# A gated cross-attention and mixture-of-experts kernel: a turn's order rearranged, evictions and a layer norm handed from VectorE to ScalarE

## The chip, the cores and the metric

The kernel runs on one core of one Trainium2 chip. A core has five engines with a queue of instructions each: TensorE (PE; matrix multiplications and transposes into PSUM), VectorE (DVE), ScalarE (ACT), GpSimd (POOL) and SyncE (SP, which here only issues DMAs). They run side by side and wait for each other on semaphores. The metric is the time of one execution on the device in microseconds, lower is better; the number to compare is the median of several runs.

## What is computed

64 batches of 128 tokens with 256 features. A gated cross attention with 16 heads of 16 features is followed by a gated mixture of 8 experts, of which each token takes its two best. Everything is float32.

```python
def attention(x, ctx, mask):                    # x, ctx: (64, 128, 256)
    q = split_heads(x @ Wq + bq)
    k, v = split_heads(ctx @ Wkv + bkv)         # first and second half of the columns
    w = softmax(q @ k.T / 4 + mask)             # 16 heads of 128 x 128 for each batch
    return (w @ v) @ Wp + bp

def experts(x):
    probs = softmax((x @ Wg + bg) / 5)
    gates = the two largest of 8, divided by their sum + 1e-9, else 0
    return sum over e of gates[e] * (gelu(x @ W1[e] + b1[e]) @ W2[e] + b2[e])

x = x + tanh(g_xattn) * attention(layernorm(x), ctx, mask)
x = x + tanh(g_ffn) * experts(layernorm(x))
```

## The kernel before, in words

**Two phases.** The first computes the attention, adds it to x, applies the second layer norm, picks each token's experts and scatters the token's row to its two experts' lists in memory (`routed_rows`). The second goes through 71 tiles of 256 listed rows. The change is in the first phase alone.

**Turns and slots.** The first phase takes the 64 batches in 16 groups of G = 4. Its loop `for t in TURNS` is written out on every engine. A turn has 8 slots w (`UNITS`), two for each batch of group t. In one turn three groups are in work: group t in its attention, group t + 1 ("next", `ahead`) in its projections, group t - 2 ("tail") in its second layer norm and router. Nothing but the order of the code in each engine's loop decides what an engine does next; an engine that waits on a semaphore holds up all that stands behind.

**A slot on TensorE.** `scores` runs 16 small matmuls for half the heads of one batch (L1011, into `psS`) interleaved with 16 that form transposed scores of the half batch 5 slots earlier (L1018, into `psT`). It waits until VectorE has taken the row maxima of the slot before (`row_max`, L718, semaphore `nm_rdy`), since there is one `psS`. After it come, in even slots, `max_transposed` (L1041), in odd slots `values_weighted` (L1032) and `project` (L1049, the output projection), and beside these one or two jobs of groups t + 1 and t - 2: transposes of context and x (`ctx_transposed` L1062, `x_transposed` L1069, `x1_transposed` L1076), keys (L1083), queries (L1090), values (L1099), router (L1108) and ranks (L1116 to L1121). These jobs share the two banks of `psW` in turn, in the order of the table `W_PLAN`: job n waits until job n - 2 has been evicted (`bank_free`). `psA` is shared by `max_transposed` and `project`, so the former waits for `residual` (`x1_rdy`).

**VectorE** takes in each slot the row maxima, then in even slots `turned` (L724, L726: transposes what `values_weighted` made, and takes reciprocals), `statistics2` (L749) and `normalize` (L731, L736; `project` waits for it), in odd slots `residual` (L743, which waits for `project` of the same slot). In slots 0 and 1 come `moments2` (L754), `statistics` and `moments` of the next group's x (L760, L765) and `normal_x1` (L780), in slot 3 `logits_out`, in slot 4 `two_best`, in slot 5 `gates`, in slots 6 and 7 `values_out` (L770, which adds the value bias), `ranks_out` and `destinations`.

**ScalarE** exponentiates (`exps`, L592), copies the transposed maxima out (`max_out`, L597) and evicts transposes, keys and queries. **GpSimd** computes the layer norms' roots (`root`), normalises x (`normal_x`, L498), adds a bias (`add_bias`), and issues the scatters (`scatter`, 8 a turn). **SyncE** issues all other DMAs: x and context of coming groups into one buffer each (`xg`, `cg`), keys and queries through `strips` (L362, 8 + 8 DMAs), and the negated maxima through `less_max` (L354, 4 DMAs after each even slot's `max_out`). `load_x` (L347) waits until TensorE has transposed the group before.

## Time and profile before

| | |
|---|---|
| median of 3 runs | 1156.29 us (1151.97 to 1157.41) |
| the profiled execution | 1153.46 us, of which its span 1151.2 us |
| busy over the span | PE 88%, DVE 73%, POOL 50%, ACT 46% |
| granted TensorE clock, mean | 0.947 |
| first phase, to the last router result | 0 to 668 us |
| second phase | 668 to 1151 us |

The rows further down come from one execution under the hardware profiler. Line numbers with L are those of the code above. The start of slot 0's row maxima marks a turn here: turn 0 starts at 38.1 us, turn 1 at 66.4, turn 2 at 101.7, turn 15 at 586.8; turns 2 to 14 repeat one pattern.

### The profile page before, as it was taken

Reading aid. Unit: us, or ns where it says so; the run is one execution under the profiler, and the core shown is the slowest. Engines: PE = TensorE matmul, PEld = TensorE weight load, DVE = VectorE, ACT = ScalarE, POOL = GpSimd, SP = SyncE. Lnnn points to the kernel's source line nnn. Section 1 sums busy time; section 2 is a strip of 40 time slices with the busy share of each in tenths; the row PEclk is TensorE's granted clock in tenths of the full one; section 3 lists DMA queues with packets and bytes.
Section 4 is the critical chain, followed back from the end, with each engine's and each line's share of the span. In section 5 each row is a group of like instructions: output and inputs, shape, how many; then the busy total and the mean of one; then the engine's idle time right before and its main releaser. Section 6 shows DMA issues by size and latency. Waiting matters only on the chain.

```text
span 1151.2 us, 32415 instructions
## 1 busy us (share of the span) xinstructions
PE 1017.2 (88%) x11436; PEld 862.7 (75%) x11437; DVE 841.0 (73%) x2126; ACT 530.6 (46%) x1021; POOL 573.1 (50%) x447
## 2 busy tenths in 40 slices
PE   3889999899988998899988608999999999999994
PEld 1566766666666766666667408999999999999994
DVE  0357777777778777877786446888888888888883
ACT  1234444344434444334433015666666666666661
POOL 7223165546545465335624231665565565555564
PEclk9889999999999999999986558999999999999997
DMA  5445443554345443444254142555555555555553
GB/s 135 101 99 133 93 133 115 148 149 123 117 138 152 112 123 115 110 130 113 89 149 167 38 152 55 93 90 83 91 90 84 90 90 82 91 94 80 89 85 38
DMA packets 115394, 122.55 MB, mean 106 GB/s; under 512 B 22112, under 2 KB 100704, under 8 KB 115296
## 3 DMA queue, kind: packets, MB, share of 16 engines
q1 hardware_dynamic: 82784, 82.84, 27.1%
q0 software_dynamic: 26592, 36.46, 18.5%
q10 hardware_dynamic: 5920, 1.90, 0.7%
q8 instruction: 68, 1.11, 0.4%
q14 instruction: 30, 0.25, 0.1%
HBM read 56.25 MB, written 47.60 MB: 90 GB/s over the span
## 4 chain that ended last, share of the span: by engine, by line
PE 66%; DVE 21%; SPq 4%; issue 3%; DMA 3%; POOL 2%; ACT 1%; POOLq 0%; DVEq 0%
PE psX L1189 17%; PE psP L1203 16%; PE psX L1011 5%; PE psP L1049 5%; DVE nm L718 4%; PE psW L1090 4%; PE psP L1032 4%; PE psW L1083 3%; PE psW L1108 3%; PE psW L1174 3%; SPq L362 2%; PE psW L1099 2%; DMA out<-y,xt 2%; DVE xr L743 2%; DVE rows L780 2%
## 5 line engine op out<-in xcount | busy, mean ns | idle before, releaser
L556 POOL DMA_INDIRECT out<-y,xt x142 | 253.5, 1785 | 214.2 <-DMA out<-y,xt 132.9
L592 ACT ACTIVATE pT<-psX 128x1024 f32<-128x1024 f32 x128 | 131.1, 1024 | 220.7 <-PE psX L1018 215.6
L678 ACT ACTIVATE hT<-psX,b1s 128x256 f32<-128x256 f32 x284 | 138.3, 487 | 163.4 <-PE psX L1189 163.4
L718 DVE TENSOR_REDUCE nm<-psX 128x8 f32<-128x1024 f32 x128 | 155.7, 1216 | 57.5 <-PE psX L1011 57.4
L1011 PEld LDWEIGHTS psX<-k_a,q_a 17*128 17x128 f32 x2048 | 127.7, 190 | 75.7 <-issue 42.4
L1011 PE MATMUL psX<-k_a,q_a 17*128 17x128 f32 x2048 | 152.0, 287 | 33.1 <-DVE nm L718 22.8
L1189 PE MATMUL psX<-xe_hi,w1s_hi 128*128 128x256 f32 x568 | 164.1, 289 | 3.5 <-DVE xe_lo L924 3.3
L1203 PE MATMUL psP<-w_hi,h_hi 128*128 x568 | 164.7, 290 | 0.0
L1189 PE MATMUL psX<-xe_lo,w1s_hi 128*128 128x256 f32 x568 | 162.3, 286 | 0.0
L1189 PE MATMUL psX<-xe_hi,w1s_lo 128*128 128x256 f32 x568 | 162.2, 286 | 0.0
L1203 PE MATMUL psP<-w_hi,h_lo 128*128 x568 | 158.9, 280 | 0.0
L1203 PE MATMUL psP<-w_lo,h_hi 128*128 x568 | 158.8, 280 | 0.0
L1018 PE MATMUL psX<-q_a,k_a 18*128 18x128 f32 x2048 | 154.6, 291 | 0.9 <-ACT pT L592 0.9
L514 POOL DMA_INDIRECT routed_rows<-rows,dest_no x128 | 126.1, 985 | 40.0 <-issue 36.8
L679 ACT ACTIVATE h_hi<-psX,b1s 128x256 fp32r<-128x256 f32 x284 | 139.2, 490 | 0.0
L489 POOL TENSOR_SCALAR var_eps<-mv 128x4 f32<-128x4 f32 x32 | 7.3, 228 | 262.4 <-DVE mv L754 218.7
L1018 PEld LDWEIGHTS psX<-q_a,k_a 18*128 18x128 f32 x2048 | 129.5, 193 | 3.0 <-issue 2.0
L1189 PEld LDWEIGHTS psX<-xe_hi,w1s_hi 128*128 128x128 f32 x568 | 109.9, 194 | 5.6 <-ACT h_hi L679 2.0
L1189 PEld LDWEIGHTS psX<-xe_hi,w1s_lo 128*128 128x128 f32 x568 | 110.3, 194 | 0.0
L1189 PEld LDWEIGHTS psX<-xe_lo,w1s_hi 128*128 128x128 f32 x568 | 110.2, 194 | 0.0
L1203 PEld LDWEIGHTS psP<-w_lo,h_hi 128*128 128x128 f32 x568 | 107.2, 189 | 0.0
L1203 PEld LDWEIGHTS psP<-w_hi,h_hi 128*128 128x128 f32 x568 | 107.2, 189 | 0.0
(148 smaller groups left out, 2084.5 us busy)
## 6 DMA issues: line engine op xcount, KB each, us to landing
xt<-routed_rows SPq DMA_DIRECT2D x71, 272.0 KB, 2.9
cg<-in_ctx SPq DMA_DIRECT2D x16, 512.0 KB, 5.2
xg<-in_x SPq DMA_DIRECT2D x16, 512.0 KB
k_a<-k_d SPq DMA_DIRECT2D x128, 64.0 KB
q_a<-q_d SPq DMA_DIRECT2D x128, 64.0 KB, 2.6
xr<-in_x SPq DMA_DIRECT2D x16, 512.0 KB, 4.1
out<-xr SPq DMA_DIRECT2D x16, 512.0 KB, 3.8
q_a<-m_sb SPq DMA_DIRECT2D x256, 2.0 KB
```

The source lines that it names most:

```text
L514: pool.indirect_dma_start(x_rows, bass.IndirectOffsetOnAxis(ap=dest_no[:, g % 2, k, b:b + 1], axis=0), rows[:, g % 2, b, :], None).then_in ...
L556: pool.indirect_dma_start(out, bass.IndirectOffsetOnAxis(ap=xt[:, k, a_, ID:ID + 1].bitcast(U32), axis=0), y[:, k % 2, a_, :], None, compu ...
L592: act.activation(pT[:, s % 3].rearrange("p i j k -> p (i j k)"), psT.rearrange("p i n -> p (i n)"), ACT.Exp).then_inc(p_rdy, 1)
L678: act.activation(hT[:, m], h, ACT.Gelu, bias=b1s[:, k % 2, m:m + 1])
L679: ins = act.activation(h_hi[:, k % 2, m], h, ACT.Gelu, bias=b1s[:, k % 2, m:m + 1])
L718: dve.tensor_reduce(nm[:, n % 2, 0:NH].rearrange("p (j i) -> p i j", i=STRIPS)[:, 2 * hf:2 * (hf + 1)], psS.rearrange("p i (j k) -> p i j ...
L1011: ins = pe.matmul(psS[:, i, j * P:(j + 1) * P], q_a[row:row + DH + 1, g % 2, j, at], k_a[row:row + DH + 1, g % 2, j, at], start=True, stop ...
L1018: ins = pe.matmul(psT[:, i, j * P:(j + 1) * P], k_a[row:row + DH + 2, gs % 2, j, at], q_a[row:row + DH + 2, gs % 2, j, at], start=True, st ...
L1032: ins = pe.matmul(psO[ROWS * i:ROWS * (i + 1), j * P:(j + 1) * P], v_a[:, g % 2, b, QUADS * i + j], pT[:, (2 * n + i // 2) % 3, i % 2, j], ...
L1049: ins = pe.matmul(psA[:, 0:D], aT[:, n % 2, c], wp[:, c], start=(c == 0), stop=(c == KC - 1))
L1189: ins = pe.matmul(bank[2 * s + q][:, (m % 2) * TR:(m % 2 + 1) * TR], w[:, s, c, m * P:(m + 1) * P], xs[:, s, c], start=(c == 0 and n == 0) ...
L1203: ins = pe.matmul(psP[:, k % 2, a * D:(a + 1) * D], hs[:, k % 2, m, a * P:(a + 1) * P], w[:, bass.ds(e, 1), m].rearrange("p e n -> p (e n) ...
```

## The change

- **Order of a turn.** The context of group t + 2 ("after") is transposed and evicted in slot 7 of turn t. Keys 0 and x transpose 0 of group t + 1 are in slot 0, x transpose 1 in slot 1, keys 1 in slot 2, queries 0 and values 0 in slot 4, queries 1 in slot 5, values 1 in slot 6. The first transpose for the router is in slot 2, the second in slot 3 ahead of `values_weighted`. `TURNS` starts one turn earlier.
- **VectorE's chain of a batch over two slots.** `residual` and `statistics2` stand at the head of the even slot after `project`, ahead of the row maxima; `normalize` at the head of the odd slot. The statistics of x are taken for group t + 2, three batches in slot 3 and the last in slot 4. `gates` is split: `picked` in slot 5, the rest in slot 7. `destinations` moves to slot 1 of the next turn.
- **Values** are evicted by ScalarE with a plain copy. The value bias is taken out of the loop: since the softmax weights sum to 1, it is multiplied by Wp once and added to bp (two matmuls and one addition ahead of turn 0).
- **Second layer norm.** VectorE computes only `nb2` = -mean * rstd; ScalarE applies it (4 activations with a scale and a bias column).
- **GpSimd** scatters before it adds the bias and normalises x (now of group t + 2). **SyncE** issues `less_max` ahead of `store` at the start of a turn.

```diff
+            (("next", "k", 0), ("next", "xT", 0)),
+            (("next", "xT", 1),),
...
+            (("after", "cT", 0), ("after", "cT", 1)),
...
+        WHOSE = {"next": 1, "after": 2, "tail": -2}
...
+        def residual_batch(t, w):
+
+            return proj_batch(t, w - 1) if w > 0 else proj_batch(t - 1, UNITS - 1)
...
             for t in TURNS:
+                if max_batch(t, 0) is not None:
+                    less_max(max_batch(t, 0))
                 if 0 <= t - 2 < NG:
                     store(t - 2)
-                if max_batch(t, 0) is not None:
-                    less_max(max_batch(t, 0))
...
-                if 2 <= t + 2 < NG or t + 2 == 1:
+                if 1 <= t + 2 < NG:
                     load_ctx(t + 2)
                 if max_batch(t, 2) is not None:
                     less_max(max_batch(t, 2))
...
-                if 2 <= t + 2 < NG or t + 2 == 1:
+                if 1 <= t + 2 < NG:
                     load_x(t + 2)
...
                 if 0 <= t - 2 < NG:
                     root2(t - 2)
-                if 0 <= t + 1 < NG:
-                    normal_x(t + 1)
+                if 0 <= t - 3 < NG:
+                    scatter(t - 3)
                 if 0 <= t < NG:
                     add_bias(t)
+                if 0 <= t + 2 < NG:
+                    normal_x(t + 2)
                 if 1 <= t <= E:
                     lower(t - 1)
-                if 0 <= t - 3 < NG:
-                    scatter(t - 3)
...
+            def values_out(g, j):
+                act.wait_ge(w_full, W_NO["v", g, j] + 1)
+                act.activation(v_a[:, g % 2, 2 * j:2 * j + 2, :, 0:DH], w_bank("v", g, j).rearrange("p (b h d) -> p b h d", b=2, h=NH), ACT.Copy
+                               ).then_inc(v_rdy, 1)
+
+            def normal_x1(g):
+                act.wait_ge(nb2_rdy, g + 1)
+                act.wait_ge(rstd2_rdy, g + 1)
+                if g >= 2:
+                    act.wait_ge(scattered[g % 2], 16 * TOP * G * (g // 2))
+                for b in range(G):
+                    ins = act.activation(rows[:, g % 2, b, 0:D], xr[:, g % 3, b], ACT.Identity, bias=nb2[:, b:b + 1], scale=rstd2[:, b:b + 1])
+                ins.then_inc(xn2_rdy, 1)
...
+                    if w == 0 and has_ahead:
+                        keys_out(ahead, 0)
+                        x_out(ahead, 0)
+                    if w == 1 and has_ahead:
+                        x_out(ahead, 1)
+                    if w == 1 and has_tail:
+                        normal_x1(tail)
+                    if w == 2 and has_ahead:
+                        keys_out(ahead, 1)
+                    if w == 2 and has_tail:
+                        x2_out(tail, 0)
+                    if w == 3 and has_tail:
+                        x2_out(tail, 1)
+                    if w == 3 and 1 <= t <= E:
+                        upper(t - 1)
+                    if w == 4 and has_tail:
                         act.wait_ge(lm_rdy, tail + 1)
                         act.activation(prob[:], logit[:], ACT.Exp, scale=1.0 / TEMP).then_inc(ex_rdy, 1)
-                    if has_ahead and w == 0:
-                        ctx_out(ahead, 0)
-                    if has_ahead and w == 1:
-                        keys_out(ahead, 0)
-                    if has_ahead and w == 2:
-                        keys_out(ahead, 1)
-                    if has_ahead and w == 4:
+                    if w == 4 and has_ahead:
                         queries_out(ahead, 0)
-                    if has_ahead and w == 5:
+                        values_out(ahead, 0)
+                    if w == 5 and has_ahead:
                         queries_out(ahead, 1)
-                    if has_ahead and w == 0:
-                        ctx_out(ahead, 1)
-                    if has_tail and w == 2:
-                        x2_out(tail, 0)
-                        x2_out(tail, 1)
-                    if has_ahead and w == 3:
-                        x_out(ahead, 0)
-                        x_out(ahead, 1)
-                    if w == 3 and 1 <= t <= E:
-                        upper(t - 1)
+                    if w == 6 and has_ahead:
+                        values_out(ahead, 1)
+                    if w == 7 and has_after:
+                        ctx_out(after, 0)
+                        ctx_out(after, 1)
...
             def normal_x1(g):
                 dve.wait_ge(rstd2_rdy, g + 1)
                 if g >= 2:
                     dve.wait_ge(scattered[g % 2], 16 * TOP * G * (g // 2))
-                for b in range(G):
-                    ins = dve.tensor_scalar(rows[:, g % 2, b, 0:D], xr[:, g % 3, b], mv2[:, b, 0:1], rstd2[:, b:b + 1], ALU.subtract, ALU.mult)
-                ins.then_inc(xn2_rdy, 1)
+                dve.scalar_tensor_tensor(nb2[:], mv2[:, :, 0], -1.0, rstd2[:], ALU.mult, ALU.mult).then_inc(nb2_rdy, 1)
                 link(dve.tensor_copy(rows[:, g % 2, :, ID].bitcast(U32), token[:]))
...
-            def gates(g):
-                gate = rows[:, g % 2, :, D:D + E]
+            def picked(g):
...
                 dve.tensor_tensor(pick16[:], one1[:], one2[:], ALU.add).then_inc(pick_rdy, 1)
-                mark(dve.tensor_tensor(slot[:], one1[:], top[:, :, 0:1].to_broadcast([P, G, E]), ALU.mult))
+
+            def gates(g):
+                gate = rows[:, g % 2, :, D:D + E]
+                mark(dve.tensor_tensor(logit[:], one1[:], top[:, :, 0:1].to_broadcast([P, G, E]), ALU.mult))
...
             def destinations(g):
+                dve.wait_ge(dve_step, steps[0])
                 mark(dve.tensor_tensor(one1[:], one1[:], slot[:], ALU.mult))
...
+            dve.tensor_copy(bv_b[:], bv_col[:].unsqueeze(2).to_broadcast([P, KC, P])).then_inc(bv_rdy, 1)
...
+                if t == 0:
+                    dve.wait_ge(bvp_rdy, 1)
+                    dve.tensor_tensor(bp_row[:], bp_row[:], psA[:, 0:D], ALU.add).then_inc(bp_sum, 1)
                 for w in range(UNITS):
+                    if w % 2 == 0 and residual_batch(t, w) is not None:
+                        residual(residual_batch(t, w))
+                        statistics2(residual_batch(t, w))
+                    if proj_batch(t, w) is not None:
+                        normalize(proj_batch(t, w))
                     if 0 <= t < NG:
                         row_max(UNITS * t + w)
                     if tok_batch(t, w) is not None:
                         turned(tok_batch(t, w))
-                    if w % 2 == 0 and proj_batch(t, w - 1) is not None and w > 0:
-                        statistics2(proj_batch(t, w - 1))
-                    if w == 0 and has_tail:
-                        statistics2(G * tail + G - 1)
-                    if tok_batch(t, w) is not None:
-                        normalize(tok_batch(t, w))
                     if w == 0 and has_tail:
                         moments2(tail)
-                    if w == 0 and has_ahead:
-                        statistics(ahead)
-                        moments(ahead)
                     if w == 1 and has_tail:
                         normal_x1(tail)
+                    if w == 1 and 0 <= tail - 1 < NG - 1:
+                        destinations(tail - 1)
+                    if w == 3 and has_after:
+                        statistics(after, range(G - 1))
                     if w == 3 and has_tail:
                         logits_out(tail)
-                    if proj_batch(t, w) is not None:
-                        residual(proj_batch(t, w))
-                    if w == 4 and has_tail:
+                    if w == 4 and has_after:
+                        statistics(after, range(G - 1, G))
+                        moments(after)
+                    if w == 5 and has_tail:
                         two_best(tail)
-                    if w == 5 and has_tail:
-                        gates(tail)
-                    if w == 6 and has_ahead:
-                        values_out(ahead, 0)
+                        picked(tail)
                     if w == 6 and has_tail:
                         ranks_out(tail)
-                    if w == 7 and has_ahead:
-                        values_out(ahead, 1)
                     if w == 7 and has_tail:
-                        destinations(tail)
+                        gates(tail)
+                        if tail == NG - 1:
+                            destinations(tail)
 
...
                 pe.wait_ge(nm_rdy, 2 * n + 2)
+                if n == 0:
+                    pe.wait_ge(bp_sum, 1)
+                if n > 0:
+                    pe.wait_ge(mT_ev, n)
...
                     if t == 0 and w == 0:
                         pe.wait_ge(const, 8)
+                        pe.wait_ge(bv_rdy, 1)
+                        for c in range(KC):
+                            ins = pe.matmul(psA[:, 0:D], bv_b[:, c], wp[:, c], start=(c == 0), stop=(c == KC - 1))
+                        ins.then_inc(bvp_rdy, 1)
```

The functions of ScalarE's loop are moved to the same slots as TensorE's jobs; `values` and `cT` on TensorE likewise.

On VectorE, from the end of slot 0 to the end of slot 1 of a middle turn, before:

```order
L754 BN_AGGR mv2<-stat2 128x2 [waits dve_step]
L754 BN_AGGR mv2<-stat2 128x2 x3
L760 BN_STATS stat<-xg 128x6 [waits x_ld]
L760 BN_STATS stat<-xg 128x6 x3
L765 BN_AGGR mv<-stat 128x2 [waits dve_step]
L765 BN_AGGR mv<-stat 128x2 x3
L718 TENSOR_REDUCE nm<-psX 128x2x4 [waits s_rdy]
L780 TENSOR_SCALAR rows<-xr,mv2,rstd2 128x256 [waits scattered1,rstd2_rdy]
L780 TENSOR_SCALAR rows<-xr,mv2,rstd2 128x256 x3
L782 CAST rows<-token 128x4
L783 TENSOR_SCALAR token<-token 128x4 [waits dve_step]
L743 SCALAR_TENSOR_TENSOR xr<-psP,gate_tanh,xr 128x256 [waits xb_rdy,proj_rdy]
```

And in the changed kernel, slot 1 of the same turn:

```order
L746 TENSOR_REDUCE nm<-psX 128x2x4 [waits s_rdy]
L800 SCALAR_TENSOR_TENSOR nb2<-mv2,rstd2 128x4 [waits scattered1,rstd2_rdy]
L801 CAST rows<-token 128x4
L802 TENSOR_SCALAR token<-token 128x4 [waits dve_step]
L853 TENSOR_TENSOR one1<-one1,slot 128x32 [waits dve_step]
L854 TENSOR_TENSOR one2<-one2,slot 128x32
L855 TENSOR_REDUCE dest<-one1 128x4 [waits dve_step]
L856 TENSOR_REDUCE dest<-one2 128x4
L857 CAST dest_no<-dest 128x8 [waits dve_step]
L771 SCALAR_TENSOR_TENSOR xr<-psP,gate_tanh,xr 128x256 [waits xb_rdy,proj_rdy]
```

The statistics of x are gone from here, the four normalising instructions are one small one (L800), `residual` has moved behind into the next slot, and the five of `destinations` (L853 to L857) have come in.

On VectorE, slot 3 to slot 4, before:

```order
L718 TENSOR_REDUCE nm<-psX 128x2x4 [waits s_rdy]
L787 TENSOR_TENSOR logit<-psW,bg_row 128x32 [waits w_full]
L790 TENSOR_REDUCE nlmax<-logit 128x4 [waits lg_ev]
L791 TENSOR_TENSOR logit<-logit,nlmax 128x32 [waits dve_step]
L743 SCALAR_TENSOR_TENSOR xr<-psP,gate_tanh,xr 128x256 [waits xb_rdy,proj_rdy]
L718 TENSOR_REDUCE nm<-psX 128x2x4 [waits s_rdy]
L724 STREAM_TRANSPOSE o_t<-psP 128x512 [waits o_rdy]
L726 RECIPROCAL rz<-o_t 128x16 [waits o_read]
L749 BN_STATS stat2<-xr 128x6 [waits x1_rdy]
```

And in the changed kernel:

```order
L746 TENSOR_REDUCE nm<-psX 128x2x4 [waits s_rdy]
L788 BN_STATS stat<-xg 128x6 [waits x_ld]
L788 BN_STATS stat<-xg 128x6 x2
L806 TENSOR_TENSOR logit<-psW,bg_row 128x32 [waits w_full]
L809 TENSOR_REDUCE nlmax<-logit 128x4 [waits lg_ev]
L810 TENSOR_TENSOR logit<-logit,nlmax 128x32 [waits dve_step]
L771 SCALAR_TENSOR_TENSOR xr<-psP,gate_tanh,xr 128x256 [waits xb_rdy,proj_rdy]
L777 BN_STATS stat2<-xr 128x6 [waits x1_rdy]
L746 TENSOR_REDUCE nm<-psX 128x2x4 [waits s_rdy]
```

Three statistics of x with their wait for the load (`x_ld`) now stand between the row maxima and the logits of slot 3, and `residual` stands behind both.

On ScalarE, slots 1 and 2, before:

```order
L592 ACTIVATE pT<-psX 128x1024 [waits t_rdy]
L616 ACTIVATE k_d<-psW,bqk 128x512 [waits k_ld1,k_ld0,w_full]
L592 ACTIVATE pT<-psX 128x1024 [waits t_rdy]
L597 ACTIVATE m_sb<-psP 16x128 [waits mT_rdy]
L616 ACTIVATE k_d<-psW,bqk 128x512 [waits k_ld1,k_ld0,w_full]
L609 ACTIVATE x2T<-psW 128x512 [waits w_full] x2
```

And in the changed kernel:

```order
L601 ACTIVATE pT<-psX 128x1024 [waits t_rdy]
L614 ACTIVATE xT<-psW 128x512 [waits w_full]
L631 ACTIVATE rows<-xr,nb2,rstd2 128x256 [waits scattered1,rstd2_rdy,nb2_rdy]
L631 ACTIVATE rows<-xr,nb2,rstd2 128x256 x3
L601 ACTIVATE pT<-psX 128x1024 [waits t_rdy]
L606 ACTIVATE m_sb<-psP 16x128 [waits mT_rdy]
L639 ACTIVATE k_d<-psW,bqk 128x512 [waits k_ld1,k_ld0,w_full]
L618 ACTIVATE x2T<-psW 128x512 [waits w_full]
```

The four activations of the second layer norm (L631) stand in slot 1, ahead of slot 2's exponentials and of the copy of the maxima (L606); one of the two evictions of `x2T` has moved on to slot 3.

## Rows read from the trace of the kernel before

**Rows 1.** Busy time by stretch: us, PE, PEld, DVE, ACT, POOL busy (instructions), granted clock, DMA share, GB/s

```profile
38.10:66.36 28.26, 26.88 (x276) 17.77 (x277) 12.88 (x18) 8.78 (x14) 8.42 (x7) 0.88 0.41 95
66.36:101.65 35.29, 33.46 (x453) 23.74 (x454) 22.66 (x45) 14.37 (x21) 10.78 (x8) 0.90 0.42 97
101.65:586.82 485.17, 439.46 (x6293) 325.06 (x6293) 374.24 (x1183) 199.74 (x307) 240.01 (x220) 1.00 0.45 123
586.82:615.30 28.48, 23.62 (x400) 18.84 (x400) 24.53 (x75) 9.30 (x15) 11.45 (x11) 0.82 0.57 190
615.30:668.00 52.70, 35.63 (x261) 28.19 (x261) 25.64 (x127) 8.00 (x12) 18.43 (x20) 0.53 0.23 83
```

**Rows 2.** Who waited for whom in one middle turn: total us, times, longest

```profile
PE psX L1011 <- DVE nm L718: 1.5, 2, 1.1
...
PE psP L1041 <- DVE xr L743: 1.0, 1, 1.0
...
PE psW L1099 <- DVE v_a L770: 0.6, 1, 0.6
...
PE psW L1076 <- ACT k_d L616: 0.3, 1, 0.3
```

**Rows 3.** PE's timeline in that turn: start us, duration us, then instruction, shapes, count

```profile
415.14 1.95 PE L1108 MATMUL psW<-wg,x2T 128*128 128x8 f32 x16
416.95 1.11 PE L1049 MATMUL psP<-wp,aT 128*128 128x256 f32 x4
417.90 1.04 PE L1069 MATMUL psW<-ident,xg 128*128 128x128 f32 x8
...
420.13 1.88 PE L1090 MATMUL psW<-xT,wq 128*128 128x512 f32 x4
...
423.05 1.08 PE L1032 MATMUL psP<-pT,v_a 128*32 128x128 f32 x32
424.06 1.99 PE L1090 MATMUL psW<-xT,wq 128*128 128x512 f32 x4
```

**Rows 4.** DVE's timeline in that turn, columns as before

```profile
404.50 1.37 DVE L760 BATCH_NORM_STATS2 stat<-xg 128x6 f32<-128x256 f32 x4
...
407.31 1.45 DVE L780 TENSOR_SCALAR rows<-xr,mv,rstd 128x256 f32<-128x256 f32 x4
...
409.36 1.22 DVE L718 TENSOR_REDUCE nm<-psX 128x8 f32<-128x1024 f32 x1
...
417.13 0.19 DVE L787 TENSOR_TENSOR logit<-psW,bg_row 128x32 f32<-128x32 f32 x1 [1.67 <-PE psW L1108]
...
429.36 1.22 DVE L718 TENSOR_REDUCE nm<-psX 128x8 f32<-128x1024 f32 x1
...
436.30 0.48 DVE L743 SCALAR_TENSOR_TENSOR xr<-psP,gate_tanh,xr 128x256 f32<-128x256 f32 x1 [1.52 <-PE psP L1049]
```

**Rows 5.** Groups of instructions, turns 2 to 14: count | busy us, mean ns | idle before

```profile
L770 DVE TENSOR_TENSOR v_a<-psW,bv_row 128x512 f32<-128x512 f32 x26 | 17.3, 666 | 0.0
```

**Rows 6.** ACT's timeline in that turn: a copy with a bias column, and one without

```profile
411.70 0.69 ACT L616 ACTIVATE k_d<-psW,bqk 128x512 f32<-128x512 f32 x1 [1.51 <-PE psW L1083]
412.29 0.59 ACT L609 ACTIVATE x2T<-psW 128x512 f32<-128x512 f32 x1
```

**Rows 7.** SyncE's queue in that turn: start us, time to issue, DMA, count

```profile
421.32 2.14 SPq L354 DMA_DIRECT2D q_a<-m_sb  x4
...
424.12 5.57 SPq L362 DMA_DIRECT2D k_a<-k_d  x8
429.74 5.04 SPq L362 DMA_DIRECT2D q_a<-q_d  x8
```

**Rows 8.** DMA issues, turns 2 to 14: count, KB each, median us to landing

```profile
xr<-in_x SPq DMA_DIRECT2D x13, 512.0 KB, 4.0
...
q_a<-q_d SPq DMA_DIRECT2D x104, 64.0 KB, 2.8
```

**Rows 9.** PE's timeline ahead of turn 0

```profile
24.72 1.07 PE L1069 MATMUL psW<-ident,xg 128*128 128x128 f32 x8 [1.76 <-POOL xg L498]
```

97 lines of the change are left out of this document (45 added, 52 removed).

## The prediction

> **What bounds the kernel now.** I read the busy times by stretch first [rows 1]. Turns 2 to 14 take 485.17 us, 37.3 us each, and TensorE is busy for 439.46 us of them. So it idles 45.7 us, 3.5 us a turn, and without idle time a turn would take 33.8 us. VectorE is busy 374.24 us, 28.8 us a turn: on average it isn't full. The list of waits of one turn [rows 2] says where the 3.5 us lie: TensorE waits for the row maxima (1.5 us), for `residual` (1.0 us), for the eviction of the values (0.6 us) and for that of the keys (0.3 us). Three of the four are VectorE's. Its timeline [rows 4] shows why: between slot 0 and slot 1 it takes four statistics of x (1.37 us, and then their moments) ahead of slot 1's row maxima, and then normalises the tail group (1.45 us) ahead of `residual`. Work that could be done at any time of a turn stands ahead of what TensorE waits for. The bound is therefore TensorE's own work plus what VectorE's order adds in slots 6, 7, 0 and 1.
>
> **The change, part by part.**
>
> TensorE's slots first. From its timeline [rows 3], start to start: the router 1.81 us, `project` 0.95, `values_weighted` 1.01, one half of the queries 1.82; the scores of a slot 1.10 (423.05 - 420.13 - 1.82). Eight transposes last 1.04 us, four 0.45 us up to the next start (estimate); keys and values are as long as queries; a transpose of the maxima costs 0.16 us (estimate). The new order then gives slots 0 to 7: 3.5, 3.5, 3.5, 5.3, 4.9, 4.9, 3.3 and 4.0 us, 32.9 us in sum; the 0.9 us up to 33.8 us I spread evenly. No work is added to the loop, so 33.8 us stays the floor.
>
> VectorE. Removed: two evictions of 0.67 us [rows 5] and 1.45 us of normalising, less 0.1 us for `nb2`: 2.7 us a turn. Moved: statistics and moments of x (1.7 us) from slot 0 to slots 3 and 4; `destinations` (0.7 us, estimate: five operations like the 0.19 us of L787 [rows 4], overlapping) from slot 7 into slot 1; most of `gates` (1.4 us, estimate likewise) from slot 5 to slot 7. From slot 2's row maxima to those of slot 6 it is 429.36 - 409.36 = 20.0 us [rows 4], so slots 6, 7, 0 and 1 take 37.3 - 20.0 = 17.3 us, in which VectorE waits once, for 1.52 us [rows 4]: 15.7 us of work. New: 15.7 - 1.3 - 1.7 - 1.35 + 1.4 = 12.8 us, beside 14.3 us of TensorE. `residual` (0.48 us [rows 4]) and one statistic fit into the 1.10 us of the slot's scores, and the row maxima (1.22 us [rows 4]) into the 2.2 us or more that TensorE has behind them in every slot. `normalize` stands a slot later and is due only at `project`, 2 us or more into the odd slot. So the waits for `nm`, `xr` and `v_a` go, 3.1 of the 3.5 us. The slack is thin, about 0.3 us at the ends of slots 7 and 1.
>
> What is late next: I followed slots 2 to 4, with slot 2's start as zero. ScalarE has the maxima out 2.45 us after a slot's scores began: in the trace SyncE issues their DMAs at 421.32 [rows 7], and slot 4 had begun at 420.13 - 0.16 - 1.10 = 418.87. In slot 1 ScalarE now also does the layer norm, 4 activations with two column operands over 256 elements. The trace has no such one. From below: half as long as the plain copy of 512, 0.3 us each; from above: the whole 0.69 us of the eviction with one column [rows 6]. A column costs 0.10 us (0.69 against 0.59), 512 elements at the slope of the exponentials some 0.43; so 0.16 + 0.22 + 0.20 = 0.58 us, 0.5 from start to start, 2.0 us for four. It starts at 3.1 us into slot 1, once x's second transpose is copied out, and ends at 5.1, where slot 2's exponentials could have started at 4.7: slot 2's maxima come 0.4 us late, at 2.85. Then 2.14 us for their four DMAs [rows 7], and `load_x` goes out at 5.0 us. Its landing isn't shown; the load of `xr`, of the same size from the same memory, takes 4.0 us [rows 8]. So x is there at 9.0 us, and VectorE, which has finished slot 3's row maxima at 5.9 us, sits in the wait for `x_ld` for 3 us. Then three statistics (1.05), the logits (three operations of 0.19 us [rows 4], 0.6 with their links) and `residual` (0.45): 11.1 us. TensorE begins slot 4 at 3.5 + 5.3 + 0.3 = 9.1, ends its scores at 10.2 and wants `residual` for the transpose of the maxima. It waits **0.9 us**. The 0.3 us are a new wait in slot 3: the router follows the second transpose by 1.01 us of `values_weighted`, and ScalarE needs the exponentials and a copy of 0.59 us in that time.
>
> The Trainium skill, "DMA: Bandwidth & Descriptors", section "Anatomy of one DMA", fits 2.0 us plus bytes over 436 GB/s to a transfer of GpSimd's kind, which for 512 KB would be 3.2 us. By it the wait in slot 4 would be 0.1 us and the forecast 10 us lower; the row of `xr` with its 4.0 us speaks against that, and other traffic (the scatter now runs beside this load) as well.
>
> SyncE's queue. From slot 4's maxima (2.45) it issues 4 DMAs (2.14), the mask (0.6), 8 for the keys (5.57) and 8 for the queries (5.04) [rows 7]. The first half of the queries lands 2.8 us [rows 8] after its last issue, at about 15.4 us from slot 4's start. Slot 0 needs it at 4.9 + 0.9 + 4.9 + 3.3 + 4.0 = 18.0 us. Four more for slot 6's maxima are out at 18.0 and landed near 19.5; slot 1 needs them at 21.5. Covered, by 2 us. If the queue were slower by more than that, it would set the turn.
>
> GpSimd: root, scatter (10 us), bias, then x. Its results are due in the next turn; 23 us of work in a turn of 35. Cost nothing.
>
> A middle turn then takes 33.8 + 0.9 + 0.3 = **35.0 us**, 2.3 us less, and 13 of them 30.2 us less.
>
> Outside of them: ahead of turn 0 the second half of the keys now stands behind the transposes of x, for which TensorE waits until 24.72 [rows 9]; that delays `strips` by about 1.5 us: +1.5. Turn 0 (28.3 us) and turn 1 (35.3 us) have TensorE waits of 1 to 2 us each: -3 together. Turn 15 (28.5 us, TensorE 23.6 busy, VectorE 24.5 [rows 1]) has no projections to hide behind; VectorE's removed 1.45 us and the shorter way from `project` to the maxima give -3. In the tail, 615 to 668 us, `picked` no longer waits for `residual`: -1.5, with +0.6 for the layer norm on the slower ScalarE inside it. Sum: -30.2 + 1.5 - 3 - 3 - 1.5 = -36.2 us. Against the profiled execution's 1153.5 us that is 1117.3. The median of the three runs is 2.8 us above that execution, well inside their spread of 5.4; I take **1117 us**.
>
> **The rivals.**
> - *No new wait.* x lands early enough and the router finds its input. A turn takes 33.8 us, 13 save 45.4, the whole 51: 1102 us. For it: 0.9 us rests on a landing that no row shows. Against it: the load can't go out before slot 2's maxima.
> - *SyncE's queue sets the turn.* If the strips take 3 us longer than in [rows 7], slot 0 waits 1 us: 36.0 us, 13 save 17, the whole 23: 1130 us. Against it: the scatter no longer runs beside the strips.
> - *VectorE stays late.* Its slack in slots 7 and 1 is 0.3 us. If each of slots 6 to 1 runs 0.4 us over, 1.6 us of the old waits stay: 36.6 us, 13 save 9, the whole 15: 1138 us.
> - *Slower: the load of x.* It decides from a landing of 6.8 us on, where the 2.8 us (36 over 13) that a turn may lose are gone; at 7.5 us (the load goes out beside the scatter and what is left of `cg` and `xr`), the wait for `residual` is 0.9 + 3.5 us, a turn 38.5 us, and 13 lose 15 us: with -6 outside, 1163 us. Against it: [rows 8].
> - *The change gives nothing* (1149 to 1158 us). TensorE's granted clock was at 0.88 and 0.90 in turns 0 and 1 and 0.53 in the tail against 1.00 in turns 2 to 14 [rows 1]; and the 33.8 us of one turn, done at 1.2 instead of 2.4 GHz, would cost as much as the whole gain. Nothing in the middle speaks for it.
>
> **How the numbers follow.** Forecast 0.50, no new wait 0.15, SyncE's queue 0.12, VectorE late 0.10, slower 0.07, nothing 0.06. The range goes from the first rival's 1102 to the third's 1138 and leaves out 0.13. A measurement of this kernel can tell about 0.5% from no change: faster by more 0.87, within 0.06, slower 0.07.
>
> **What would show it.** In the changed profile the row maxima of turns 2 to 14 should repeat every 35.0 us; VectorE should wait once a turn for the load of `xg`, for 2 to 4 us; TensorE's transpose of the maxima should wait for `xr` by 0.5 to 1.3 us in slot 4, the router for `x2T` by 0.2 to 0.4 us, and the scores for `nm` hardly at all; each activation of the layer norm should take 0.58 us. A turn at 33.8 us would refute the new wait, waits for `nm` in slots 7 to 1 the thin slack, and waits of the scores for `q_a` the 2 us of SyncE.

## The result: 1.1% slower, where 3.4% faster was forecast

| | before | after |
|---|---|---|
| median | 1154.13 us (1150.56 to 1157.41, 4 runs) | 1166.14 us (1163.74 to 1171.11, 4 runs) |
| profiled execution, its span | 1153.46, 1151.2 us | 1163.74, 1161.5 us |
| turns 2 to 14, one turn | 485.17, 37.3 us | 497.63, 38.3 us |
| all the rest of the span | 666.0 us | 663.9 us |
| mean granted clock | 0.947 | 0.920 |

The ratio is 1.011, with a 95% interval of 1.0062 to 1.0159. The predicted 1117 us and its range, 1102 to 1138, were missed on the wrong side. All of the loss is in turns 2 to 14, where a turn was to take 35.0 us.

The changed kernel's busy times by stretch (columns as in [rows 1]: stretch, us, PE, PEld, DVE, ACT, POOL busy, granted clock, DMA share, GB/s). The first four rows are turn 0, turn 1, turns 2 to 14 and turn 15; the last three are turn 11 alone, in three pieces:

```profile
41.71:68.94 27.23, 25.16 (x276) 16.83 (x277) 11.50 (x17) 9.86 (x16) 8.43 (x7) 0.94 0.44 103
68.94:102.88 33.94, 30.47 (x453) 21.68 (x454) 23.44 (x45) 15.95 (x23) 10.86 (x8) 1.00 0.42 101
102.88:600.51 497.63, 472.56 (x6285) 340.74 (x6285) 371.10 (x1106) 238.61 (x383) 232.83 (x214) 0.90 0.46 120
600.51:629.00 28.49, 22.95 (x420) 18.26 (x419) 24.10 (x77) 11.98 (x19) 11.66 (x11) 0.94 0.62 210
450.20:466.30 16.10, 15.39 (x222) 11.32 (x226) 11.74 (x31) 9.66 (x16) 9.07 (x10) 1.00 0.62 195
466.30:473.10 6.80, 5.05 (x34) 2.72 (x30) 6.59 (x17) 1.41 (x3) 2.95 (x4) 0.50 0.07 24
473.10:488.41 15.31, 15.31 (x239) 11.74 (x238) 10.42 (x40) 6.87 (x10) 5.68 (x5) 1.00 0.43 72
```

TensorE has not become idle: it is busy for 472.56 us instead of 439.46, with as many matmuls. Its idle time fell from 45.7 to 25.1 us, as was meant. But the granted clock of these turns is 0.90, where it was 1.00. The last three rows show how: for 6.8 us in the middle of turn 11 TensorE runs at 1.2 instead of 2.4 GHz, and at full clock on either side. That happens once in each of turns 2 to 14, for 3.4 to 10.2 us, 95.6 us in all. In the kernel before it happened once in these turns, for 3.4 us.

The two waits of TensorE in turns 2 to 14 of the changed kernel (total us, times, longest), which answer to [rows 2]:

```profile
PE psP L1069 <- DVE xr L771: 16.6, 15, 2.3
PE psW L1136 <- ACT x2T L618: 8.5, 13, 0.7
```

The waits for row maxima, keys and values are gone. What is left is two waits. Where they stand, TensorE's timeline of turn 11 shows (start, duration, then the instruction; the scores between the rows are left out), which answers to [rows 3]:

```profile
461.29 1.08 PE L1056 MATMUL psP<-pT,v_a 128*32 128x128 f32 x32
463.08 1.92 PE L1136 MATMUL psW<-wg,x2T 128*128 128x8 f32 x16 [0.70 <-ACT x2T L618]
464.86 1.11 PE L1077 MATMUL psP<-wp,aT 128*128 128x256 f32 x4
...
469.38 0.45 PE L1069 MATMUL psP<-ident,nm 128*128 128x128 f32 x1 [1.75 <-DVE xr L771]
469.62 3.64 PE L1118 MATMUL psW<-xT,wq 128*128 128x512 f32 x4
```

The router waits 0.70 us behind `values_weighted`, then come `project` and the scores of slot 4, and the transpose of the maxima waits 1.75 us for `residual`. The clock falls at 466.30, just behind `project` and ahead of the second wait; so it does in 12 of the 13 turns, and in turn 10 behind the second wait. The queries (L1118) take 3.64 us instead of 1.88 [rows 3].

VectorE's timeline in the same place, which answers to [rows 4]:

```profile
465.31 1.08 DVE L788 BATCH_NORM_STATS2 stat<-xg 128x6 f32<-128x256 f32 x3 [2.72 <-DMA xg<-in_x]
466.31 0.17 DVE L806 TENSOR_TENSOR logit<-psW,bg_row 128x32 f32<-128x32 f32 x1
466.51 0.19 DVE L809 TENSOR_REDUCE nlmax<-logit 128x4 f32<-128x32 f32 x1
466.74 2.10 DVE L810 TENSOR_TENSOR logit<-logit,nlmax 128x32 f32<-128x32 f32 x1
468.76 0.47 DVE L771 SCALAR_TENSOR_TENSOR xr<-psP,gate_tanh,xr 128x256 f32<-128x256 f32 x1
```

and GpSimd's:

```profile
465.44 0.96 POOL L522 DMA_INDIRECT routed_rows<-rows,dest_no  x1 [0.30 <-issue]
466.42 2.35 POOL L515 TENSOR_TENSOR xr<-xr,bp_row 128x1024 f32<-128x1024 f32 x1
```

The wait for the load of x (2.72 us) is there as forecast. But a small subtraction of 32 columns, L810, takes 2.10 us, and `residual` stands behind it. L810 ends at 468.84, and GpSimd's bias addition, whose two inputs are in SBUF as L810's are, at 468.77. In the kernel before, the bias was added ahead of the scatters. In the turn of [rows 4] that was over at 415.23, and the logits came 1.9 us later:

```profile
412.88 2.35 POOL L507 TENSOR_TENSOR xr<-xr,bp_row 128x1024 f32<-128x1024 f32 x1
```

So the second wait is longer than forecast for a reason that isn't the load.

The transfers and the layer norm, from the DMA issues and from ScalarE's group of turns 2 to 14, which answer to [rows 8] and to the estimate made from [rows 6]:

```profile
xr<-in_x SPq DMA_DIRECT2D x13, 512.0 KB, 5.4
...
q_a<-q_d SPq DMA_DIRECT2D x104, 64.0 KB, 2.4
...
xg<-in_x SPq DMA_DIRECT2D x12, 512.0 KB, 4.2
```

```profile
L631 ACT ACTIVATE rows<-xr,nb,rstd 128x256 f32<-128x256 f32 x52 | 26.8, 589 | 0.0
```

### The profile page after: what moved, and what is told of

The parts are those of the page before. It is cut to its first block, busy times and chain, and to the rows that moved or that the text cites. A ratio compares the mean times of both kernels' runs of the same rounds, so it can differ in the third digit from the quotient of the medians.

```text
span 1161.5 us, 32464 instructions
## 1 busy us (share of the span) xinstructions
PE 1045.1 (90%) x11440; PEld 876.2 (75%) x11441; DVE 835.3 (72%) x2048; ACT 581.2 (50%) x1117; POOL 572.2 (49%) x447
## 3 DMA queue, kind: packets, MB, share of 16 engines
q8 instruction: 68, 1.11, 0.4%
## 4 chain that ended last, share of the span: by engine, by line
PE 71%; DMA 7%; DVE 7%; issue 4%; SPq 4%; ACT 4%; ACTq 1%; POOL 1%; DVEq 0%; POOLq 0%
PE psX L1220 17%; PE psP L1234 17%; PE psX L1035 8%; PE psW L1118 6%; PE psW L1127 5%; DMA xg<-in_x 5%; PE psP L1056 4%; PE psW L1111 3%; PE psP L1077 3%; PE psW L1205 3%; SPq L362 2%; PE psX L1042 2%; ACT rows L631 2%; SPq L370 2%; PE psW L1097 1%
## 5 line engine op out<-in xcount | busy, mean ns | idle before, releaser
L1035 PEld LDWEIGHTS psX<-k_a,q_a 17*128 17x128 f32 x2048 | 133.1, 198 | 48.8 <-issue 38.4
L1035 PE MATMUL psX<-k_a,q_a 17*128 17x128 f32 x2048 | 158.8, 297 | 8.4 <-DVE nm L746 4.8
L1042 PE MATMUL psX<-q_a,k_a 18*128 18x128 f32 x2048 | 162.2, 301 | 0.3 <-ACT pT L601 0.2
L522 POOL DMA_INDIRECT routed_rows<-rows,dest_no x128 | 125.7, 982 | 68.7 <-DVE dest_no L857 34.4
L1042 PEld LDWEIGHTS psX<-q_a,k_a 18*128 18x128 f32 x2048 | 136.1, 202 | 2.2 <-issue 1.3
```

The lines of the kernel that those rows point to most:

```text
L522: pool.indirect_dma_start(x_rows, bass.IndirectOffsetOnAxis(ap=dest_no[:, g % 2, k, b:b + 1], axis=0), rows[:, g % 2, b, :], None).then_in ...
L1035: ins = pe.matmul(psS[:, i, j * P:(j + 1) * P], q_a[row:row + DH + 1, g % 2, j, at], k_a[row:row + DH + 1, g % 2, j, at], start=True, stop ...
L1042: ins = pe.matmul(psT[:, i, j * P:(j + 1) * P], k_a[row:row + DH + 2, gs % 2, j, at], q_a[row:row + DH + 2, gs % 2, j, at], start=True, st ...
```

## The experiments

The question is what makes the clock fall, and what makes `residual` late. The theories: **(A)** stretches in which TensorE's array has little to do, because it waits or because its matmuls are narrow (`values_weighted`, router, scores), make the clock fall; the change lengthened such a stretch. Narrow means here that a matmul uses few rows or columns of the array or streams few columns: 17 or 18 rows in the scores, 32 columns of weights in `values_weighted`, 8 columns in the router. **(B)** The clock falls because TensorE or the chip is busier. **(C)** GpSimd's bias addition and VectorE's operations with two inputs from SBUF exclude each other. In the table, "falls" are the times at which the granted clock fell to 0.5 in turns 2 to 14, and "turn" is a thirteenth of the time from turn 2's row maxima to those of turn 15; both are from one profile each. The medians are of 4 to 10 executions.

| run | falls | turn us | median us | ratio to before |
|---|---|---|---|---|
| before | 1 | 37.3 | 1154.1 | |
| after | 13 | 38.3 | 1166.1 | 1.011 (1.006 to 1.016) |
| e1_x2t_early | 12 | 38.1 | 1176.1 | 1.016 (1.007 to 1.025) |
| e2_bias_late | 12 | 38.0 | 1162.4 | 1.007 (1.002 to 1.012) |
| e3_stats_late | 12 | 36.8 | 1145.6 | three at 1144.7 to 1147.2 us, one at 1124.9 |
| e5_fill | 7 | 37.3 | 1156.7 | 1.001 (0.997 to 1.005) |
| e4_all_three | 4 | 34.8 | 1115.6 | 0.966 (0.960 to 0.972) |
| e6_v0_in_slot3 | 3 | 35.2 | 1129.1 | 0.976 (0.970 to 0.982) |
| e7_v0_bias | 1 | 34.8 | 1123.7 | 0.971 (0.967 to 0.976) |
| e9_stats_fill | 8 | 37.2 | 1153.3 | 0.995 (0.992 to 0.998) |
| e12_v0_stats | 6 | 35.8 | 1133.0 | 0.978 (0.974 to 0.982) |
| e14_stats_fill_mid | 3 | 34.9 | 1119.0 | 0.967 (0.958 to 0.976) |
| e15_v0_stats_mid | 0 | 34.4 | 1118.2 | 0.966 (0.956 to 0.975) |
| e16_x2t_stats_mid | 6 | 34.7 | 1117.1 | 0.963 (0.955 to 0.972) |
| e18_fill_in_router | 0 | 34.5 | 1119.9 | 0.968 (0.965 to 0.972) |
| e19_q0_in_slot3 | 1 | 34.9 | 1128.3 | 0.973 (0.968 to 0.978) |
| e8_before_x2t_late | 2 | 37.4 | 1152.9 | 0.999 (0.995 to 1.003) |
| e11_before_xt_first | 1 | 37.6 | 1157.5 | 1.000 (0.997 to 1.004) |
| e13_before_xt_x2t | 10 | 40.1 | 1201.8 | 1.039 (1.034 to 1.043) |
| e17_before_filled | 2 | 38.3 | 1165.8 | 1.011 (1.007 to 1.015) |

**One part undone at a time.** First the router's second transpose back in slot 2, so that the router doesn't wait:

```diff
                         x1_transposed(tail, 0)
+                        x1_transposed(tail, 1)
...
-                    if w == 3 and has_tail:
-                        x1_transposed(tail, 1)
```

> The changed kernel with one thing undone: the second transpose for the router (x2T 1) and its eviction stand in slot 2 again, as before the change, so that the router in slot 3 no longer waits for ScalarE. In the changed kernel the router waits 0.7 us a turn, and TensorE's clock falls to 1.2 GHz for 3.4 to 10.2 us in every one of turns 2 to 14, each time 1 to 3 us after that wait. Theory A (the clock falls because of that wait followed by the router's narrow matmuls): the falls of turns 2 to 14 vanish or become rare; a turn goes from 38.3 us to 34.5 to 35.5 us, the whole to about 1120 us (1110 to 1130). Theory B (the clock falls because TensorE as a whole is busier, 95% of turns 2 to 14 against 91%): the falls stay, at least one in each turn; only the 0.7 us go and the whole is about 1157 us (1152 to 1162), or more if the load on TensorE brings longer falls.

The router's wait went, the falls stayed. Most of them now stood behind the wait for `residual`, which had grown to 31.2 us (from 16.6), and four behind `values_weighted`, router and `project` with no wait in between. So the router's wait alone is not the cause. The median, above both forecasts, doesn't belong to this edit's turns: turns 2 to 14 took 495.7 us, 1.9 less than in the changed kernel, and the profile's extra time lies behind them, where turn 15 and all that follows took 574.2 us at clock 0.89 instead of 561.0 at 0.92. What made that part longer is not shown.

Then GpSimd's bias addition behind its normalising of x:

> The changed kernel with GpSimd's addition of the output bias (add_bias) moved behind normal_x. In the changed kernel VectorE's subtraction on the logits in slot 3 takes 2.10 us in the profiled turn where it took 0.19 before, and it ends when GpSimd's addition of two SBUF operands ends. Theory C (the two engines can't read two operands each from SBUF at once, the subtraction waits for the addition): the subtraction takes 0.2 us again, the wait of the transpose of the maxima for residual falls from 1.4 to 1.8 us to 0.9 us or less; with the clock falls in place the whole gains 5 to 15 us: 1150 to 1160 us. Rival (the subtraction is slow for another reason, say its link to the operation ahead): it still takes 2 us, and the whole stays at 1166 us within 3.

And the statistics of x all in slot 4, behind `residual`:

> The changed kernel with all four statistics of x in slot 4, behind residual and the row maxima, instead of three of them in slot 3. VectorE no longer waits for the load of x ahead of residual. As predicted for the change, that wait is worth 0.9 us a turn (I had put 3 us of VectorE's waiting there; the trace shows 2.7 to 4.0). Theory A on the clock: the falls begin ahead of this wait and stay; the whole gains the wait of residual (1.4 to 1.8 us a turn) less what else becomes late: 1140 to 1152 us. Rival (the clock falls because of this wait of 1.4 to 1.8 us, the longest of TensorE's in a turn): the falls vanish, the whole is 1100 to 1120 us.

e2 brings L810 from 1.73 us back to 0.19 us, as theory C has it, and the wait for `residual` from 16.6 to 10.3 us; its median is 2 us above the range expected. e3 takes that wait away, to a single one of 0.9 us, and saves 1.5 us a turn; its L810 takes 0.20 us, since the logits now come before the bias addition. TensorE's two waits in turns 2 to 14 of e3:

```profile
PE psW L1134 <- ACT x2T L618: 8.4, 13, 0.7
PE psP L1067 <- DVE xr L771: 0.9, 1, 0.9
```

In both the router still waits 8.4 us in 13 turns, and the clock falls 12 times. So the wait for `residual` alone isn't the cause of the falls either. e3's profile is of one of its three longer executions, with a mean clock of 0.920 over the whole span. The fourth, at 1124.9 us, had 0.938, so it had less time at half clock; how many falls that were, no profile shows.

**Filling the wait.** Six matmuls of 128 columns go into the place where the router waits:

```diff
+                for j in range(6):
+                    pe.matmul(w_bank("logits", g, 0)[:, 0:P], ident[:], ident[:], start=True, stop=True)
                 pe.wait_ge(x2T_ev, KC * (g + 1))
```

> The changed kernel with six 128-column matmuls of the identity matrix added in front of the router's wait, into the bank that the router then overwrites. They fill the 0.7 us that TensorE waits there and change nothing else; all waits of other engines stay. Theory A (the clock falls because of the wait ahead of the router and the router's narrow matmuls): the falls of turns 2 to 14 vanish or become rare although TensorE has more work; a turn takes 35 to 36 us, the whole about 1130 us (1115 to 1140). Theory B (the clock falls because TensorE is busier): the falls stay in every turn or become longer; the whole is 1163 to 1175 us.

TensorE has more work, and the kernel got 9.4 us faster: theory B falls, which expected 1163 to 1175 us. The 1115 to 1140 us expected of theory A were missed as well. The 7 falls that are left all stand behind the wait for `residual` (20.9 us in sum between 140 and 560 us). Most turns without a fall took 36.4 us, those with a fall 38 to 39.

**Useful work in the stretch.** Values 0 of the next group move from slot 4 to slot 3, between `values_weighted` and router; e7 also moves the bias addition as e2 does:

> The changed kernel with the first half of the values (8 matmuls of 256 columns, 1.8 us) and its eviction moved from slot 4 to slot 3, between values_weighted and the router. The run with the second transpose moved back showed that the falls of the clock don't hang on the router's wait alone: they came after slot 3 without it as well, or after the wait of the transpose of the maxima in slot 4. Theory A2 (the clock falls when TensorE has been little occupied for a few us, by values_weighted, the router and the scores as much as by waits): values 0 break up that stretch and hide the router's wait, so no fall follows the router any more; the wait for residual in slot 4 stays at about 1.4 us (VectorE's subtraction still falls on GpSimd's addition) and brings a fall in some turns, as with the six filling matmuls. A turn takes 35.2 us without a fall, 37 with one; the whole 1125 to 1150 us. Theory B (a busier TensorE brings the falls): at least one fall a turn, 1155 us or more.

> The version before this one (values 0 in slot 3) with GpSimd's addition of the bias moved behind normal_x as well. Both stretches of little work are then gone from TensorE. Theory A2: hardly any fall in turns 2 to 14; the wait for residual is below 0.3 us; a turn takes 33.8 us and the whole 1105 us (1100 to 1118). Theory B: TensorE is now as busy as it can be, so there are more falls than in any other version, and the whole is 1145 us or more.

The same instructions in another order, and 13 falls become 3, all behind the wait for `residual`, and 1. Now SyncE's queue begins to show: in e7 the scores wait 6.2 us for queries and maxima in the 13 turns.

**All three parts undone** (e1, e2 and e3 together):

> The changed kernel with the three single edits together: second transpose for the router back in slot 2, GpSimd's addition of the bias behind normal_x, and all statistics of x in slot 4. Nothing waits in slots 3 and 4, but the narrow run of values_weighted, router, project and scores stays in one piece. If waits alone let the clock fall: no falls, 33.9 us a turn, 1105 us. Theory A2 (little work counts like waiting): falls after the router in a part of the turns (it was 4 of 12 falls without the router's wait), 35 to 36.5 us a turn, 1125 to 1140 us. Theory B: a fall in each turn, 37.3 us, 1150 us.

e4 has 1115.6 us, 3.4% below the kernel before. Single, the three parts gave +0.9%, -0.3% and -1.8% against the changed kernel's median, together -4.3%. In turns 2 to 14 alone, where the edits are, they saved 1.9, 4.0 and 19.0 us, and together 45.4: while one wait was left, the profiles kept 12 falls. The 4 falls of e4 stand in slot 3 behind `values_weighted` and router, with no wait in between. Three of its turns have a slot 6 of 5.97 us instead of 3.64. There VectorE and GpSimd meet again:

```profile
301.82 3.21 DVE L758 TENSOR_TENSOR o_t<-o_t,rz 128x256 f32<-128x256 f32 x1
```

```profile
300.07 2.37 POOL L515 TENSOR_TENSOR xr<-xr,bp_row 128x1024 f32<-128x1024 f32 x1
302.39 2.37 POOL L527 TENSOR_TENSOR w_lo<-w2s,w_hi 128x1024 fp32r<-128x1024 f32 x1
```

L758, `normalize`, takes 0.41 us in other turns. Here it ends only after two operations of GpSimd with two inputs, at 305.03.

**The collision by itself.** e9 joins e3's and e5's edits. e14 is e9 with the bias addition between the fourth and the fifth scatter, where VectorE has nothing of two inputs:

```diff
-                    scatter(t - 3)
+                    scatter(t - 3, range(TOP * G // 2))
                 if 0 <= t < NG:
                     add_bias(t)
+                if 0 <= t - 3 < NG:
+                    scatter(t - 3, range(TOP * G // 2, TOP * G))
```

> The changed kernel with both of its cures that worked alone: all statistics of x in slot 4, behind the residual (no wait for the residual in slot 4), and six matmuls of 128 columns, whose result nothing reads, in the router's wait of slot 3. Theory that the clock falls when TensorE has little array work for some us (waits, the narrow values_weighted, the router's 8-column matmuls, scores) in one run: with the wait gone and the thin stretch filled, no fall is left in turns 2 to 14, turns of 33.4 to 34 us, 1100 to 1110 us. Rival, the clock falls because the chip as a whole (or TensorE) works more in the changed kernel: falls stay in at least half of the turns or get more, turns of 35 to 37 us, 1125 to 1150 us.

> The changed kernel with statistics of x in slot 4 and six matmuls in the router's wait (as in the run before it), and GpSimd's bias addition between the fourth and the fifth scatter, where VectorE has nothing to do but row maxima of slot 3. Theory that a bias addition and VectorE's operations with two inputs from SBUF exclude each other: the logits' subtraction takes 0.19 us again, the wait of slot 4 for the residual (1.9 us a turn) goes, with it the falls of the clock that stood behind it; turns of 33.4 to 34 us, 1098 to 1108 us. Rival, that subtraction is long for another reason (the scatters, ScalarE): it stays above 1 us and the time stays within 1145 to 1158 us.

e9 missed its expectation, and showed more than it was made for. The groups of the subtraction between 140 and 560 us (count | busy, mean ns | idle before), in e9:

```profile
L810 DVE TENSOR_TENSOR logit<-logit,nlmax 128x32 f32<-128x32 f32 x11 | 30.5, 2769 | 0.4
```

and in e14:

```profile
L812 DVE TENSOR_TENSOR logit<-logit,nlmax 128x32 f32<-128x32 f32 x12 | 2.3, 192 | 0.4
```

The fill lets the router end 0.7 us later than in e3, and that put the subtraction back beside the bias addition: it took 2.77 us and came out at the addition's end, with no statistics in the way. The wait for `residual` stayed at 20.7 us. Moving that one operation of GpSimd took it away entirely, and 34 us off the kernel. TensorE has no wait at all in turns 2 to 14 of e14; its busy time is the whole 453.64 us. And yet the clock falls three times, each time in the scores behind `project`, at 152.5, 292.5 and 432.4 us.

Values 0 in slot 3 with the same two cures (e12 has the statistics only in slot 4, e15 also the bias addition moved):

> The changed kernel with values 0 of the next group moved from slot 4 into slot 3 between values_weighted and router (useful work instead of filler), and all statistics of x in slot 4. Theory of little array work in a run: dense matmuls stand in the middle of the thin run and the wait for the residual is gone, so no fall in turns 2 to 14, turns of 33.4 to 33.9 us, 1095 to 1108 us. Rival, the order doesn't matter, a fall comes with the amount of work: falls in at least half of the turns, 1125 us or more. A third: SyncE's queue, whose queries leave earlier, sets slot 0 by then: turns of 34.5 us, waits of the scores for q_a of 1 us a turn, 1112 to 1118 us.

> The changed kernel with values 0 in slot 3 between values_weighted and router, statistics of x in slot 4 and the bias addition between the fourth and fifth scatter. Theory of port and clock together: wait for the residual gone, no or at most two falls in turns 2 to 14, turns of 33.4 to 34 us, 1095 to 1107 us. Rival, some falls come without any wait (two of that kernel's turns without the bias moved fell behind values, router, project, scores): falls in 4 or more turns, 1108 to 1120 us.

e12 kept the collision (2.39 us) and waits for `residual` of 18.5 us, behind which four of its six falls stand; the other two have no wait ahead of them in slot 3. In e15 the collision is gone, these waits are down to 5.5 us, and no fall is left. e15's turns of 34.4 instead of 33.6 us are these and SyncE's queue, for which the scores wait 6.0 us in the 13 turns, up to 1.2 us at a time.

**The stretch in the kernel before.** If A holds, it must be possible to break the clock there. In e8 the second transpose for the router moves to slot 3, ahead of `values_weighted`. In e11 the eight transposes of x stand ahead of `values_weighted`, instead of behind `project`. e13 has e11's order and the second transpose for the router directly ahead of it, so that it waits; e17 fills e13's wait with the six matmuls:

```diff
+                    if has_ahead and w == 3:
+                        x_transposed(ahead, 0)
+                        x_transposed(ahead, 1)
                     if pv_batch(t, w) is not None:
                         values_weighted(pv_batch(t, w))
...
+                        x1_transposed(tail, 1)
                         router(tail)
```

> The kernel before with one thing of the change alone: the second transpose for the router and its eviction in slot 3, ahead of values_weighted, where the router then waits for ScalarE by 0.6 to 0.7 us; VectorE's order, ScalarE's share and all else as before. Theory A2: the clock, steady at 2.4 GHz in turns 2 to 14 of the kernel before but for one fall of 3.4 us, now falls in several turns right after slot 3, though less often than in the changed kernel, since 8 transposes still follow project; the whole becomes 10 to 45 us slower: 1165 to 1200 us. Rival (the falls come with the fuller TensorE of the new order and not with slot 3): the clock stays, and the whole is 1155 us plus or minus 8, since the wait for keys in slot 2 of 0.3 us goes and one of 0.6 comes.

> The kernel before with one piece of the order of the changed one: the eight transposes of x of slot 3 stand ahead of values_weighted instead of behind project, so that values_weighted, router, project and the scores of slot 4 follow one another. No instruction is added and no wait is meant to come in (x is normalised 1 us before). Theory of little array work in a run: TensorE's clock now falls in most of turns 3 to 14 behind project, where it fell in one, and each such turn takes 1.5 to 2.5 us more: 1165 to 1185 us. Theory that a fall needs a real wait of 0.7 us inside the run: falls in 0 to 3 turns, 1150 to 1160 us.

> The kernel before with the transposes of x ahead of values_weighted, and besides the second transpose for the router directly ahead of the router, which so waits 0.7 us or more for its eviction: the changed kernel's slot 3, wait included, in the kernel before. Theory that a thin run with a wait in it makes the clock fall: a fall in nearly every one of turns 3 to 14, turns of 39 to 41 us, 1180 to 1210 us; the same time as the run without the wait, plus 0.7 us a turn, if the wait is not needed for it. Rival, the fall comes from something else in the changed kernel (more work on ScalarE, GpSimd's order, VectorE's order, transfers at another time): falls in 0 to 3 turns, and the cost is the wait alone, 13 times 0.7 us = 9 us, 1160 to 1168 us.

> The kernel before with x's transposes ahead of values_weighted and the second transpose for the router directly ahead of the router (1201.8 us, a fall in 8 of turns 2 to 14), and six matmuls of 128 columns in the router's wait, whose result nothing reads. Theory that idle time of the array inside the thin stretch makes the clock fall: 0 to 2 falls in turns 2 to 14, turns of 37.3 to 38.0 us, 1152 to 1165 us. Rival, the place of the transposes (the order alone) makes it fall, whether the array idles or not: falls in 6 turns or more, 1185 us or more.

e8 settled nothing: its router waited only 0.15 us. e11 missed what A expected of it: without a wait the clock didn't fall there (its one fall is in slot 0 of turn 2, behind a wait for a transfer, and so is one of e13's ten). e13 hit, with nine falls in slot 3. A wait of 0.78 us a turn, 10.1 us in all, made the kernel 44 us slower than e11; 33 us of it lie in turns 2 to 14 of the profiles. TensorE's timeline of one such turn of e13:

```profile
474.08 0.65 PE L1077 MATMUL psW<-ident,rows 128*128 128x128 f32 x4
475.51 2.04 PE L1109 MATMUL psW<-wg,x2T 128*128 128x8 f32 x16 [0.78 <-ACT x2T L609]
477.41 2.05 PE L1050 MATMUL psP<-wp,aT 128*128 128x256 f32 x4
```

and of e17:

```profile
459.08 0.66 PE L1077 MATMUL psW<-ident,rows 128*128 128x128 f32 x4
459.57 1.50 PE L1107 MATMUL psW<-ident 128*128 128x128 f32 x12
460.91 1.85 PE L1111 MATMUL psW<-wg,x2T 128*128 128x8 f32 x16
462.62 1.11 PE L1050 MATMUL psP<-wp,aT 128*128 128x256 f32 x4
```

`project` takes 2.05 us in e13, where the clock fell, and 1.11 us in e17. The order is the same; the array's idle time alone is filled, with work that nobody needs, and 36 us come back, 24 of them in turns 2 to 14. The other executions say the same: their mean clock is 0.912 to 0.921 in the four of e13, 0.941 to 0.954 in the ten of e11 and 0.948 to 0.959 in the ten of e17. A holds in the kernel before as well, in this form: in a stretch of narrow matmuls an idle time of 0.8 us brought falls in nine of 13 turns, where there were none without it.

**Without a wait in the stretch.** e16 joins e1's and e3's edits with e14's bias addition. e18 puts four matmuls of 128 columns ahead of its router's last two; e19 puts queries 0 between its router and `project` instead:

```diff
                 for b in range(G):
+                    for j in range(4 if b == G - 1 else 0):
+                        pe.matmul(w_bank("logits", g, 0)[:, P:2 * P], ident[:], ident[:], start=True, stop=True)
                     for k in range(KC):
```

> The changed kernel with the second transpose for the router back in slot 2 (no wait of the router), statistics in slot 4 and the bias addition between the scatters. No filler. In the version with the bias addition last (1115.6 us), three turns had a slot 6 of 5.97 instead of 3.64 us, where it met VectorE's normalize, and four turns a fall of the clock without a wait. Theory of the port: no slot 6 above 4 us; that takes 7 us off, 1106 to 1112 us with the four falls left. Rival, the long slot 6 has another cause: it stays, 1113 to 1120 us.

> The version with the second transpose for the router in slot 2, statistics in slot 4 and the bias addition between the scatters (1117.1 us, turns of 33.64 us, and 6 falls of the clock in turns 2 to 14 behind values_weighted, router, project without any wait, 1.6 or 3.25 us each, 14.6 us in all), plus four matmuls of 128 columns inside the router, ahead of its last two matmuls; nothing reads their result. They cost 0.45 us a turn, 6 us in all. Theory that the falls come from a long stretch with little array work: falls in 0 to 2 turns, turns of 34.1 us, 1106 to 1111 us. Rival, the fill doesn't matter where nothing waits: 6 falls again, 1121 to 1126 us.

> The same version, with useful work in the place of filler: queries 0 moved from the start of slot 4 to slot 3, between router and project. Theory of the stretch with little array work: no falls in turns 2 to 14 and turns of 33.6 us, 1100 to 1106 us, if SyncE's queue holds. Rival: slots 4 to 7 get 1.85 us shorter, and SyncE, whose queue is busy without a gap from slot 4's maxima to slot 0, comes late by 0.5 to 0.8 us: turns of 34.2 to 34.4 us with waits of the scores for q_a, 1108 to 1113 us. Second rival, the falls stay (4 or more): 1115 us or more.

Turns 2 to 14 by the windows view, of e16:

```profile
105.49:556.76 451.27, 446.83 (x6285) 326.38 (x6285) 352.96 (x1105) 238.96 (x383) 233.10 (x214) 0.97 0.51 132
```

and of e18:

```profile
104.41:553.21 448.80, 444.00 (x6389) 329.81 (x6389) 351.57 (x1105) 238.69 (x383) 233.09 (x214) 1.00 0.51 133
```

e16 has no slot 6 above 3.65 us, so the collision explains those of e4 too. That it is hardly faster (turns 2 to 14 take 451.3 us, and 452.2 in e4) goes with its two falls more. Its turns take 33.6 us where the clock holds and 35.3 or 36.9 where it falls, six times, each in slot 3 in or behind `project`. One of them (`project` takes 1.80 us instead of 1.11):

```profile
395.87 1.08 PE L1055 MATMUL psP<-pT,v_a 128*32 128x128 f32 x32
396.88 1.95 PE L1135 MATMUL psW<-wg,x2T 128*128 128x8 f32 x16
398.69 1.80 PE L1076 MATMUL psP<-wp,aT 128*128 128x256 f32 x4
```

Nothing is waited for there. TensorE's only wait in these turns is one of 0.34 us for the keys in slot 2 (4.4 us in 13 turns), which e18 has as well. e18 has no fall, with clock 1.00 and 13 turns of 34.5 us, and e19 one. Over all executions the mean clock is 0.937 to 0.945 in the four of e16 and 0.951 to 0.961 in the six of e18. So the narrow stretch alone is enough for a fall in some turns, and four wide matmuls in its middle end that here. It is no rule that wide matmuls always do: e14 with its six ahead of the router kept three falls, e17 two. What decides between two turns of e16 that look alike, no row shows; it stays open. In time e18 gains little: its fill costs 0.9 us a turn, twice what was reckoned, and turns 2 to 14 take 448.8 us instead of 451.3. e19's slots 4 to 7 are shorter by the moved queries, and SyncE's queue sets slot 0, as its first rival said (6.1 us of waits of the scores); its profile is of its slowest execution, so only waits and falls are read from it.

**The best versions.** e4, e14, e15, e16 and e18 lie between 1115.6 and 1119.9 us, and their intervals overlap: each is 3.2 to 3.7% faster than the kernel before, and none is shown to be better than the next. The medians of e7, e12, e14 to e16, e18 and e19 were 5 us or more above the upper end of what the favoured theory expected, also where the falls came out as expected. Part of that lies outside of turns 2 to 14: turn 15 and all that follows took 560 us in e4's profile and 568 in e15's, with as many matmuls, at clock 0.92 and 0.91. No run was made for that part.

## Why the prediction was wrong

- **The floor of 33.8 us: right.** In e15, where the clock holds, TensorE is busy for 434.88 us of turns 2 to 14, 33.5 us a turn. The slots, too: forecast for 5, 6, 7, 0 and 1 were 4.9, 3.3, 4.0, 3.5 and 3.5 us, measured in turn 11 were 4.89, 3.38, 4.00, 3.52 and 3.57. The waits for row maxima, keys and values went.
- **The rival on the clock: the step that failed.** The prediction named the price, that a turn's work at 1.2 GHz would cost as much as the whole gain, and then set it aside with "Nothing in the middle speaks for it". What spoke for it was in the trace of the kernel before, whose one fall in these turns stands in just this place, slot 3 of turn 5, at clock 0.50 from 229.62 to 233.03, with `project` at 1.84 us instead of 1.11:

```profile
227.57 1.95 PE L1108 MATMUL psW<-wg,x2T 128*128 128x8 f32 x16
229.38 1.84 PE L1049 MATMUL psP<-wp,aT 128*128 128x256 f32 x4
```

Behind it eight transposes of x followed in that kernel [rows 3]. The change took them out, so that `values_weighted`, router, `project` and scores follow one another, narrow matmuls all of them but `project`, and it put 0.3 us of waiting into this stretch by its own sum and 0.9 us behind. The forecast priced those waits as time only, and not as idle time on which the clock hangs. Measured, the mean turn of 38.3 us is 33.5 of work, 0.65 of the router's wait, 1.3 of the wait for `residual`, and the remaining **2.9 us** are the half clock. TensorE's busy time says the same: 472.56 us against 434.88 in e15, for as many matmuls, is 2.9 us a turn. By the prediction's terms it should have been zero.
- **"GpSimd ... Cost nothing": wrong.** Only its amount of work and its due times were reckoned. The bias addition moved behind the scatters and so onto VectorE's logits, where it held a subtraction for 1.9 us longer. The Trainium skill, "GPSIMD Engine Reference", section "1. Specifications", says that GpSimd's SBUF interfaces are shared with VectorE and contend with VectorE's instructions that have two inputs from SBUF. The trace agrees: 2.10 us against 0.19 us, and only in instructions of that kind; the row maxima, which read PSUM, keep their 1.22 us. This rule spoke against the change and was not weighed.
- **The wait for `residual`: mechanism half right, size off.** The load of x landed after 4.2 us (forecast 4.0), and VectorE waited 2.72 us for it (forecast 3). But the wait of TensorE was 1.75 us in turn 11 and 1.3 us in the mean of 13 turns (forecast 0.9), because of the collision with the bias addition: where that is moved away and the load stays, it is 10.3 us in 10 times in e2, 0.8 us in the mean of 13 turns, near the forecast.
- **The router's wait: 0.65 us instead of 0.3.** The term was less than half of what it should have been, and its size mattered less than its place.
- **ScalarE and SyncE: right in the turn, the slack too large.** The four activations took 0.59 us each (forecast 0.58). SyncE's queue wasn't late in the changed kernel. But its slack was less than the forecast's 2 us: in the later turns of e15 slots 4 to 7 are 1.2 to 1.4 us shorter than in e14, and slot 0 is 0.7 us longer, 4.2 us.
- **Outside of the middle: right in sign, a third in size.** The whole rest came out 2.1 us shorter instead of 6. The prologue cost 3.6 us (forecast 1.5), turns 0 and 1 gave 2.4 (forecast 3), turn 15 and what follows gave 3.4 (forecast 4.5).
- **The rivals.** "Slower" had the right sign and nearly the right time (1163 us), but that is luck, since its mechanism was wrong: in turns 2 to 14 no load of x took more than 5.9 us to land, where it asked for 6.8. With the waits cured, e4, e14 and e16 take 1115.6 to 1119.0 us. That this is the forecast's 1117 is a coincidence: the forecast had the waits in and no falls, and these versions have 3 to 6 falls instead. They stay 13 us or more above the 1102 us of "no new wait".

## What to carry to other kernels

Before an order is tightened, mark the stretches in which TensorE's matmuls are narrow, and keep every new wait, however short, out of them: 0.8 us of idle time made a turn 2.5 us longer in one kernel (e13 against e11), and 2.9 us of a turn went to the clock in the other. Put wide matmuls between narrow ones: that brought 13 falls down to 3 without an added instruction (e6), though not to none. When an operation of GpSimd with two SBUF inputs is moved, look at what VectorE does at that time, since an instruction of VectorE with two SBUF inputs can stand until GpSimd is through (up to 3.2 us instead of 0.4 in these runs). And undo suspected parts together too: in turns 2 to 14 the three cures saved 25 us as the sum of three single runs, and 45 us together.

## What the hardware did that was not expected

- The granted clock fell to 1.2 GHz with TensorE 95% busy in turns 2 to 14, mostly behind single idle times of 0.7 to 2.7 us, and in e14 and e16 behind none. The Trainium skill, "TensorE: Matmul & The Clock Gate", section "A second HAM failure mode: psum-queue depth-cycling", tells of another kernel, in bf16, in which short idle times between groups of matmuls make the clock swing. The rows of e13 and e17 agree as far as idle times go, and put a number on it: 36 us for filling a wait of 0.8 us in each turn. The falls of e14 and e16 had no such idle time.
- The exclusion between VectorE and GpSimd is total while it lasts. L810 took 1.73 us in the mean in the changed kernel, 2.77 us in e9 and 0.19 us in e14. In all 11 turns of the changed kernel and all 12 of e9 in which the two met, it ended 0.06 us behind the bias addition's end, in e9 even though it had begun 0.3 to 0.5 us before the addition. VectorE's `residual`, with one input in PSUM, kept its 0.48 us beside the same addition in ten turns of e3. One `normalize` (0.41 us) stood for 3.21 us behind two such operations in a row.
- Adding work made the kernel faster: six matmuls without a use took 9.4 us off the changed kernel (e5 against after) and 36 us off e13 (e17).
